# A recurrent cell on one core: narrower last columns, a one-step loop, and three quarters of the input gates made inside it

**Profiler page.** How to read it: one execution, slowest core, us unless ns; L and a number is a source line. 1 busy time by engine, 2 the same in 40 slices (tenths; PEclk the granted TensorE clock), 3 DMA queues, 4 the chain that set the end, 5 groups by cost and what they waited for, 6 DMA issues and landing times. The chain is left out here.

```text
span 7362.7 us, 485992 instructions
## 1 busy us (share of the span) xinstructions
PE 6012.1 (82%) x209195; PEld 3961.7 (54%) x209195; DVE 2571.9 (35%) x11980; ACT 1697.6 (23%) x8390; POOL 891.6 (12%) x2042
## 2 busy tenths in 40 slices
PE   6857999999999999997888888888888888888731
PEld 5524555555555555554785666666666666666510
DVE  5324444444444121111332222222222222222267
ACT  0122333333333333332001111111111111111111
POOL 0011111111111881000000000000000000000000
PEclk9978999999999999998999999999999999999965
DMA  1011111111111110000221111111111111111100
GB/s 46 0 49 33 33 33 33 33 33 34 33 34 33 43 42 3 0 0 14 104 101 7 7 7 7 7 7 7 7 7 7 7 7 7 7 7 7 20 13 7
DMA packets 753961, 162.32 MB, mean 22 GB/s; under 512 B 700137, under 2 KB 716941, under 8 KB 753892
## 3 DMA queue, kind: packets, MB, share of 16 engines
q1 hardware_dynamic: 702564, 86.79, 7.9%
q0 software_dynamic: 47872, 54.13, 2.6%
q10 hardware_dynamic: 3456, 20.48, 0.7%
HBM read 132.90 MB, written 28.16 MB: 22 GB/s over the span
## 5 line engine op out<-in xcount | busy, mean ns | idle before, releaser
L1674 PE MATMUL ps_rows<-whh,h_pair 128*4 128x320 f16 x34944 | 1304.7, 299 | 86.2 <-issue 2.2
L1073 PE MATMUL ode_busy<-ode_busy_x,ode_busy_w 128*32 128x384 f16 (+2 forms) x17216 | 1117.0, 326 | 22.5 <-issue 14.1
L1674 PEld LDWEIGHTS ps_rows<-whh,h_pair 128*4 128x4 f16 x34944 | 735.8, 84 | 511.5 <-DVE h_pair L1562 156.9
L1574 DVE COPY gate_rows<-ps_rows_last 128x192 f32<-128x192 f32 x624 | 222.9, 357 | 1710.8 <-PE ps_rows_last L1674 1710.8
L1067 PEld LDWEIGHTS ode_psa<-ode_a,ode_w2t 128*32 128x32 f32 x19968 | 422.4, 109 | 709.6 <-ACT ode_a L1176 563.4
L1186 DVE SCALAR_TENSOR_TENSOR ode_part<-ode_b 128x1 f32<-128x1 f32 x624 | 111.5, 179 | 1608.4 <-ACT ode_b L1178 1608.4
L1609 ACT COPY gate_rows<-ps_rows 128x320 f32<-128x320 f32 x624 | 265.4, 425 | 1675.9 <-PE ps_rows L1674 1675.9
L1178 ACT ACTIVATE ode_b<-ode_psa 128x1 f32<-128x1 f32 x2496 | 427.1, 171 | 881.0 <-PE ode_psa L1067 881.0
L1067 PE MATMUL ode_psa<-ode_a,ode_w2t 128*32 128x1 f32 x19968 | 607.9, 180 | 1.7 <-issue 1.5
L1084 PE MATMUL ode_pso<-whh 125*32 125x170 f32 (+3 forms) x9600 | 564.8, 311 | 26.6 <-issue 26.5
L1674 PE MATMUL ps_rows_last<-whh,h_pair 128*4 128x192 f16 x19968 | 522.0, 246 | 0.0
(11 more groups left out here) (494 smaller groups left out, 9725.0 us busy)
## 6 DMA issues: line engine op xcount, KB each, us to landing
xg_buf<-xg_scratch SPq DMA_DIRECT2D x1248, 16.0 KB, 1.9
split_raw<-in_whh_t SPq DMA_DIRECT2D x64, 256.0 KB, 2.6
ig_w<-in_wih_t SPq DMA_DIRECT2D x8, 2048.0 KB, 11.3
xg_scratch<-ig_out ACTq DMA_DIRECT2D x16, 832.0 KB, 3.5
xg_scratch<-ig_out ACTq DMA_DIRECT2D x8, 836.0 KB, 3.5
whh<-h_scratch SPq DMA_DIRECT2D x105, 62.5 KB, 2.2
h_scratch<-mlp_h SPq DMA_DIRECT2D x40, 125.0 KB, 2.3
whh<-up_scratch,whh POOLq DMA_INDIRECT x208, 5.4
```

The lines of the kernel that those rows point to most:

```text
L1073: nc.tensor.matmul(ps_busy[32 * j:32 * j + 32, 0:cols], busy_w[:, 32 * j:32 * j + 32], busy_x[:, 0:cols], start=True, stop=True, skip_grou ...
L1574: nc.vector.tensor_copy(gsb[:, FIRST:D], psb[:, 0:D - FIRST]).then_inc(S["evac_v"], 1)
L1674: m = nc.tensor.matmul(out[32 * j:32 * j + 4, :], hpair[:, c, 2 - 2 * part:6 - 2 * part], whh[:, at + lo:at + hi], start=(part == 0 and c ...
```

**Old kernel.**

- time, median of 3 (lowest to highest): 7357.54 us (7352.1 to 7362.11)
- the profiled execution: time, span: 7364.46 us, 7362.7 us
- mean granted TensorE clock: 0.954
- TensorE matmuls, busy: 6012.1 us (82%)
- VectorE, ScalarE, GpSimd, busy: 2571.9, 1697.6, 891.6 us
- matmuls over columns 0 to 319 (L1674), 56 a step: 1304.7 us busy
- matmuls over columns 320 to 511 (L1674), 32 a step: 522.0 us busy
- matmuls that turn rows to columns (L1718), 32 a step: 397.9 us busy
- first and last start of the matmuls of input gates (L1448): 3553.9 and 3827.0 us
- first and last start of the step's input matmuls (L1701): 3861.2 and 6924.9 us

**Reference program.**

```python
h, c = _lstm_activate(x[:, 0] @ W_ih[0].T + b_ih[0] + b_hh[0], c0)
def step(carry, x_t):
    h, c = carry
    sel_in = jnp.concatenate([h, c, x_t], axis=-1)
    logits = sel_in @ W_sel.T + b_sel
    onehot = jax.nn.one_hot(jnp.argmax(logits, axis=-1), Sx, dtype=x_t.dtype)
    g_all = jnp.einsum('bi,sgi->bsg', x_t, W_ih) + jnp.einsum('bh,sgh->bsg', h, W_hh) + b_ih + b_hh
    g = jnp.einsum('bsg,bs->bg', g_all, onehot)
    i, f, g, o = jnp.split(g, 4, axis=-1)
    c = jax.nn.sigmoid(f) * c + jax.nn.sigmoid(i) * jnp.tanh(g)
    h = jax.nn.sigmoid(o) * jnp.tanh(c)
    return (h, c), h
```

**Patch.** The stage ahead of the recurrence makes the input gates of the first 157 tokens only. Those of the other 468 are made in the recurrence, in three blocks of 156 tokens: for each of 64 blocks of outputs two steps do half of the contraction each (two float32 matmuls of 156 columns), with weights loaded for that step; VectorE evicts each half, and a group of eight is stored to the same scratch tensor. TensorE's loop runs one step a turn, and its edge moves from behind the turning matmuls to ahead of them. The last 192 columns are done as two sides of 96, stacked on different rows of one bank, so the copy is over 96 columns, and three matmuls with eight columns replace six with four behind it. GpSimd now copies the next token's input gates into a buffer of one token. The order of the weights in HBM is changed to fit. `EARLY` is 157, `BLOCKS` 3, `BLOCK` 156, `QUADS` 64, `LEAD` 6, `FIRST` 320, `LAST` 96, `PER` 2.

```diff
+QUADS = CELLS * 16
+BLOCKS, BLOCK = 3, 156
+EARLY = N - BLOCKS * BLOCK
...
-                for k, (t, l, s, pair, at, n, c, j) in enumerate(jobs):
-                    if k % (len(TOKENS) * STORE) == 0:
+                for k in range(QUADS):
+                    l, u = k // STORE, k % STORE
+                    if u == 0:
                         pe.wait_ge(w_in[l % 2], 16 * (l // 2 + 1))
                     if k >= 4:
 
                         pe.wait_ge(S["moved"], k - 3)
-                    for kc in range(KC):
-                        m = nc.tensor.matmul(ps[k % 4][:, 0:n], w[l % 2][:, kc, j * D + c * 128:j * D + (c + 1) * 128], xt[:, kc, at:at + n], start=(kc == 0), stop=(kc == KC - 1))
+                    for c in range(KC):
+                        m = nc.tensor.matmul(ps[k % 4][:, 0:EARLY], w[l % 2][:, u, c, :], xt[:, c, 0:EARLY], start=(c == 0), stop=(c == KC - 1))
...
+                def load_gates(g, token):
+                    for h in range(2):
+                        sp.dma_start(xgb[:, g, h, :].rearrange("p (s e) -> p s e", s=CELLS), xg[:, h, :, ds(token, 1), :].rearrange("s p t e -> p s (t e)")).then_inc(xg_in[g], 16)
+                def gates_of_next_turn(i, g):
+                    sp.wait_ge(S["x_now"], i * UN + (g + 1))
+                    load_gates(g, i * UN + (UN + 1 + g))
+                def load_late(quad, half):
+                    cols = slice(half * PER * 128, (half + 1) * PER * 128)
+                    sp.dma_start(late_w[:], wih_in[ds(quad, 1), :, cols].rearrange("j k m -> k (j m)")).then_inc(S["late_in"], 16)
+                with sp.Fori(0, BLOCKS) as o:
+                    with sp.Fori(0, QUADS // GROUP) as group:
+                        with sp.Fori(0, GROUP) as u:
+                            quad = sp.snap(group * GROUP + u)
+                            for g in range(UN):
+                                gates_of_next_turn(o * TURNS + quad, g)
+                                sp.wait_ge(S["late_used"], o * (UN * QUADS) + quad * UN + (g + 1))
+                                load_late(quad + g, 1 - g)
+                        sp.wait_ge(S["late_moved"], o * QUADS + group * GROUP + GROUP)
+                        sp.dma_start(xg_groups[ds(group, 1), :, ds(o * BLOCK + EARLY, BLOCK), :].rearrange("q p t e -> p (q t) e"), late_out[:]).then_inc(S["late_stored"], 16)
...
+                    if more:
+                        v.wait_ge(S["x_now"], k + 1)
+                        v.sem_inc(S["seen_v"], 1)
                     v.wait_ge(S["tanh_c"], k + 1)
                     nc.vector.tensor_tensor(hcur[:], ok[:], tc[:], ALU.mult).then_inc(S["h_made"], 1)
-                    nc.vector.tensor_tensor(hpair[:, :, 2], ok[:], tc[:], ALU.mult).then_inc(S["h_made"], 1)
+                    nc.vector.tensor_tensor(hpair[:, :, LEAD], ok[:], tc[:], ALU.mult).then_inc(S["h_made"], 1)
                     v.wait_ge(S["h_made"], k * 2 + 2)
-                    nc.vector.tensor_tensor(hpair[:, :, 3], hcur[:], hpair[:, :, 2], ALU.subtract).then_inc(S["hp_ready"], 1)
+                    nc.vector.tensor_tensor(hpair[:, :, LEAD + 1], hcur[:], hpair[:, :, LEAD], ALU.subtract).then_inc(S["hp_ready"], 1)
...
-                    nc.vector.tensor_copy(gsb[:, FIRST:D], psb[:, 0:D - FIRST]).then_inc(S["evac_v"], 1)
-                    cell(k)
+                    nc.vector.tensor_copy(gsb[:, FIRST:], psb[:, 0:LAST]).then_inc(S["evac_v"], 1)
+                    cell(k, more)
...
+                def late_part(q, o, group, u, quad):
+                    slot = late_out[:, :, ds(u, 1)].rearrange("p t e -> p (t e)")
+                    if q == 0:
+                        v.wait_ge(S["late_stored"], o * (2 * QUADS) + group * 16 + 16)
+                        v.sem_inc(S["seen_v"], 1)
+                        v.wait_ge(S["late_used"], o * (UN * QUADS) + quad * UN + 1)
+                        nc.vector.tensor_scalar(slot, ps_late[:, 0:BLOCK], bias[:, ds(quad, 1)], scale[:, ds(quad, 1)], ALU.add, ALU.mult).then_inc(S["late_part"], 1)
+                    else:
+                        v.wait_ge(S["late_part"], o * QUADS + quad + 1)
+                        v.sem_inc(S["seen_v"], 1)
+                        v.wait_ge(S["late_used"], o * (UN * QUADS) + quad * UN + 2)
+                        nc.vector.scalar_tensor_tensor(slot, ps_late[:, 0:BLOCK], scale[:, ds(quad, 1)], slot, ALU.mult, ALU.add).then_inc(S["late_moved"], 1)
+                with v.Fori(0, BLOCKS) as o:
+                    with v.Fori(0, QUADS // GROUP) as group:
+                        with v.Fori(0, GROUP) as u:
+                            quad = v.snap(group * GROUP + u)
+                            i = v.snap(o * TURNS + quad)
+                            for q in range(UN):
+                                step(i * UN + (q + 1))
+                                choose(i * UN + (q + 2))
+                                late_part(q, o, group, u, quad)
...
+                def gates_now(buffer, turns):
+                    g.wait_ge(xg_in[buffer], turns * 32 + 32)
+                    g.sem_inc(S["seen_g"], 1)
+                    nc.gpsimd.tensor_copy(xnow[:], xgb[:, buffer]).then_inc(S["x_now"], 1)
...
+                    def first(e, part, c):
+                        for j in range(4):
+                            at = e * CELL_COLS + (part * KC + c) * GATES + j * D
+                            m = nc.tensor.matmul(psg[32 * j:32 * j + 4, e * BANK:e * BANK + FIRST], hpair[:, c, LEAD - 2 * part:LEAD - 2 * part + 4], whh[:, at:at + FIRST],
+                                                 start=(part == 0 and c == 0), stop=(part == 1 and c == KC - 1), skip_group_check=True)
+                        return m
+                    def last(e, side, part, c):
+                        lead = LEAD - 4 * side - 2 * part
+                        for j in range(4):
+                            at = e * CELL_COLS + (part * KC + c) * GATES + j * D + FIRST + side * LAST
+                            m = nc.tensor.matmul(psb[32 * j:32 * j + 8, 0:LAST], hpair[:, c, lead:lead + 8], whh[:, at:at + LAST],
+                                                 start=(side == 0 and part == 0 and c == 0), stop=(side == 1 and part == 1 and c == KC - 1), skip_group_check=True)
+                        return m
+                    pe.wait_ge(S["hp_ready"], k)
+                    for c in range(AHEAD):
+                        for e in range(CELLS):
+                            first(e, 0, c)
+                    pe.wait_ge(S["best"], k)
+                    pe.sem_inc(S["seen_pe"], 1)
+                    s = pe.value_load(code[0:1, 0:1])
+                    def recurrent(e):
+                        for part in range(2):
+                            for c in range(KC):
+                                if (part, c) >= (0, AHEAD):
+                                    m = first(e, part, c)
+                        m.then_inc(S["rows_first"], 1)
+                        for side in range(2):
                             for part in range(2):
                                 for c in range(KC):
+                                    m = last(e, side, part, c)
+                        m.then_inc(S["rows_last"], 1)
+                        for j in range(4):
+                            m = nc.tensor.matmul(psc[32 * j:32 * j + 32, 0:16], ident[:, 32 * j:32 * j + 32], xnow[:, :, e * 8:(e + 1) * 8], start=True, stop=False, skip_group_check=True)
+                        m.then_inc(S["xg_used"], 1)
...
-                        pe.wait_ge(S["evac_a"], k)
-                        turn(0)
-                        turn(1)
-                        turn(2, (0, 1))
-                        pe.wait_ge(S["evac_v"], k)
-                        turn(2, (2, 3))
-                        turn(3).then_inc(S["gates"], 1)
...
+                def gates_of(k):
+                    def turn(c, j, at):
+                        nc.tensor.matmul(psc[32 * j:32 * j + 32, c:16:4], gsb[:, at:at + 32], gsel[:, 0:4], start=False, stop=(c >= 2), skip_group_check=True)
+                    def turn_pair(j):
+                        return nc.tensor.matmul(psc[32 * j:32 * j + 32, 0:16].rearrange("p (s c) -> p c s", c=KC)[:, 2:4, :], gsb[:, FIRST + 32 * j:FIRST + 32 * j + 32], gsel[:, 4:12],
+                                                start=False, stop=True, skip_group_check=True)
+                    pe.wait_ge(S["evac_a"], k)
+                    for c in range(2):
+                        for j in range(4):
+                            turn(c, j, c * 128 + j * 32)
+                    for c in range(2, 4):
+                        turn(c, 3, 256 + (c - 2) * 32)
+                    pe.wait_ge(S["evac_v"], k)
+                    for j in range(3):
+                        m = turn_pair(j)
+                    m.then_inc(S["gates"], 1)
+                def late_products(o, quad, p):
+                    pe.wait_ge(S["late_in"], o * (16 * UN * QUADS) + quad * (16 * UN) + p * 16 + 16)
```

(138 more changed lines are left out.)

115 lines of the change are left out of this document (58 added, 57 removed).

**After the run.** Slower: a run takes 2.7% more time than it did.

| | before | with the change |
|---|---|---|
| time, median (lowest to highest) | 7354.44 us (7349.69 to 7362.11), 10 runs | 7553.72 us (7516.03 to 7585.26), 9 runs |
| ratio | | 1.0266, interval 1.0241 to 1.0291 |
| mean granted clock | 0.954 | 0.943 |
| first input-gate matmul to first choice of a set | 3554 to 3854 us | 3548 to 3655 us |
| first to last choice, 624 of them | 3068 us | 3461 us |

The kernel became 199 us slower. Of the profiled executions (spans 7362.7 and 7551.0 us) the changed one was 198 us earlier at the first choice: 192.6 us from the stage of the input gates (299.9 us before, 107.3 with the change), and 5.8 us that it was ahead when that stage began. From the first choice to the last it lost 392 us (3460.7 - 3068.4). The times of the changed kernel also scatter over 69 us, those of before over 12; its slowest run had a granted clock of 0.938, its fastest 0.948.

What follows compares the result with a forecast made beforehand. The prediction took the gate stage as bound by TensorE's columns, then by weight loads, and each 4.90 us step as one chain. It summed 7357 - 175 - 90 + 30 + 38 = 7160 us, 7070 to 7270 in 8 of 10 cases.

Steps and rivals of the forecast that it cites:

- The stage of the input gates ahead of the recurrence: Input gates before the recurrence: fewer, narrower passes leave weight loads as the bound, about 100 us, saving 175 us.
- 64 matmuls of 96 columns as long as 32 of 192, and a shorter copy: Last columns of each step: matmuls stay at 0.83 us, copy and passes behind it shrink, saving 0.145 us a step, 90 us.
- The strongest way to end slower: Last columns: narrow matmuls follow only every 20 ns, adding 0.64 us a step, about 7560 us; any slowdown over 0.2%: 0.13.
- The loop's edge ahead of the turning matmuls: Each step: the moved edge has only about 0.2 us before the copy ends, costing perhaps 0.05 us a step, 30 us.
- Late matmuls: In 384 steps: four added passes, 0.53 us and a weight load, nearly fit a 0.69 us gap; 0.1 us a step, 38 us.
- GpSimd's new copy: In the recurrence: the new copies on GpSimd run beside the long matmuls and cost nothing.
- the late weight loads and evictions: In the recurrence: late weight loads and VectorE's late evictions run beside the long matmuls and cost nothing.

**Why the prediction was wrong.**

The prediction was 7160 us, faster; the kernel took 7554 us, slower.

**The main cause.** The narrow last columns and the loop's edge ahead of the turning matmuls don't go together. An edge is the register work and the branch at the end of a loop's turn; TensorE's sequencer runs it, and the array's next work starts only behind it (in one step of a kernel with narrow columns the branch ends at 5151.27 us and the next weight load starts at 5151.41). The turning matmuls are those that turn the rows to columns; they need VectorE's copy of the last columns. The change made 64 matmuls of 96 columns out of 32 of 192, and moved the edge from behind the turning matmuls to ahead of them, onto the chain of the step. The sequencer issues ahead of the array. With 32 wide matmuls it is 0.31 us ahead when it reaches the end of a step's products, and the loop's branch (0.21 us) and register work vanish in that lead and in the wait for the copy. With 64 narrow matmuls the lead is 0.07 us, and the edge lies bare on the chain. Why narrow matmuls leave so little lead was not isolated: there are twice as many instructions for the same array time (0.85 against 0.83 us).

The change with its last columns made wide again, and nothing else, took 7328.5 us instead of 7553.7: 225 us, more than the whole loss of 199, came with the narrow columns. With all input gates made ahead and TensorE's nested loops made one flat loop of one step a turn, wide columns took 7356.8 us and narrow ones 7737.9 us; narrow ones with the edge moved behind the turning matmuls took 7280.1 us. The kernel before, wide with the edge behind, took 7354 us. So neither the narrow matmuls nor the edge's place costs anything much alone.

**The stage of the input gates ahead of the recurrence, forecast 175 us saved.** The mechanism held, the size was a little low: from its first matmul to the first choice of a set the stage took 107 us instead of 300, 193 us less. The loads of the weights took 11.6 us each and set its pace, as said. The forecast's 100 us for the new stage counted the first load, its 273 us for the old one did not. One reading in it is wrong: 208 columns in 178 ns are 1.17 columns a nanosecond, which is half of 2.4 GHz, while the clock granted to that stretch was 0.97. The sum used only the ratio of 157 to 208 columns and took no harm.

**64 matmuls of 96 columns as long as 32 of 192, and a shorter copy, forecast 90 us saved.** The durations were right: 0.85 us for the 64 against 0.83, the copy 0.26 against 0.36 us. That was partly luck, as the rows given for it showed weight loads close together and no matmuls. With the edge out of the way the step fell from 4.90 to 4.79 us, and the kernel to 0.9889 of before, about 80 us. The strongest way to end slower, that narrow matmuls follow each other only every 20 ns, did not happen; its 7560 us is close to the measured time by chance. It named the right part for a wrong reason.

**The loop's edge ahead of the turning matmuls, forecast 0.05 us a step, 30 us.** This is the step that failed. The sum took the 0.2 us that TensorE had left before the copy's end with wide columns, and did not count that the narrow columns shorten both that wait (by 0.10 us) and the sequencer's lead (by 0.24 us). The flat loop with narrow columns took 5.10 us a step with the edge ahead of the turning and 4.79 with it behind: 0.31 us, not 0.05. Counted from the last weight load of a step's products, the turning starts 0.62 us later and the copy ends 0.47 us later; with wide columns in the same loop it is 0.38 and 0.57. An estimate from these figures: had the lead stayed, the turning would have begun 0.24 us earlier and the edge would have cost 0.07 us, near the forecast. In the steps that carry late matmuls, those of the input gates made inside the recurrence, the edges of two nested loops meet in every second step, which took 5.67 us against 5.31; the prediction had no term for it. With wide columns that second edge costs as much (5.48 against 5.13), 0.35 x 192 = 67 us.

**Late matmuls, forecast 0.1 us a step, 38 us.** With narrow columns the size held or was too high: taking the late work out while its loops stayed shortened the steps with one edge by 0.10 us and those with two by 0.04 us at full clock. What the sum lacked is what the nested loops around them add: without any late work these steps still took 5.21 and 5.63 us, against 5.10 in the flat loop. With wide columns a late step with one edge took 5.13 us against 4.91 for a plain one, 0.22 us; how much of that is matmuls and how much the nest was not separated. GpSimd's new copy was free, as forecast: the flat loop with wide columns had it and took 4.91 us a step, against 4.90 before. Whether the late weight loads and evictions were free was not isolated.

**Code and clock.** The prediction had no term for either. The change loaded 34 blocks of 16 KB of code in the recurrence, all in ten steps of 9.9 to 14.0 us, at the start and where one loop gives way to another, 73 us more than other steps; with wide columns it was 10 blocks and steps of at most 9.4 us. And 38 further steps had a stretch at the lower clock of 1.2 GHz, 62 us more than others. Behind three of the changes of loop such steps follow in a row, so part of the clock's cost may come from the waits for code; this was not isolated.

**What to carry to other kernels.**

Before moving a loop's edge or a branch, look at what the sequencer issues just ahead of it: here long matmuls hid it, and twice as many short ones of the same total didn't, though the array's time was unchanged. Put the edge where the engine waits for another one anyway, as behind the turning matmuls here, and don't nest a loop of two turns on the chain. And count the code of a loop's body: doubling its matmuls in every branch can push a body over what stays loaded, or make each change of loop a stall.

**What the runs showed of the hardware.**

- **The sequencer's lead.** 0.31 us behind 32 matmuls of 192 columns, 0.07 us behind 64 matmuls of 96, in kernels that differ in nothing else on TensorE but the last columns and their turning. The Trainium skill (TensorE: Matmul & The Clock Gate, Architectural detail: the array is 16× 32×32, not 1× 128×128) gives TensorE a queue of 64 instructions. The trace agrees that there is a lead to hold; no run here shows its depth.
- **Branches.** A loop's compare-and-branch took 208 ns (median of 155), with 36 and 29 ns of register work beside it. The Trainium skill (Advanced Engine Details and Errata, Control Flow Timing) gives about 108 ns; here the trace's 208 ns decides.
- **Code.** With narrow columns and two steps in the loop's body, the body was loaded again in each of 312 turns, 9 blocks of 16 KB, and the kernel took 13148 us; a body of one step was not loaded again (7 blocks in the whole recurrence).
- **The clock.** In the flat loop with narrow columns and the edge ahead of the turning, TensorE was idle 1.25 us in a step (median at full clock), and 167 steps had a stretch at 1.2 GHz; such a step took 6.8 us instead of 5.10. With the same matmuls and the edge behind the turning it was idle 0.64 us, a step took 4.79 us, and there were 2 such steps, both at the start. So the bare edge cost more through the clock, 167 x 1.71 = 286 us, than by itself, 0.31 x 624 = 193 us. In the nested loops the late work kept the clock up: 48 such steps with it, 301 without.
